# A two-layer graph network on one core: the mask's diagonal block is made on POOL a tile ahead and copied in, and DVE no longer raises the diagonal

## The chip, the cores and the metric

The kernel runs on one core of a Trainium2 chip. The metric is the device time of one execution in microseconds (us), the median of several runs. One further execution is recorded by the hardware profiler; all rows below are of that one.

## The reference

The input x is 4096 x 256; adj is 4096 x 4096 with entries 0 or 1. The first layer is attention with 8 heads of width 64, masked by the adjacency:

```python
eye = jnp.eye(n)
adj = jnp.maximum(adjacency_matrix, eye)
scores = jnp.einsum('hqk,hmk->hqm', q, k) * kd ** (-0.5)
scores = scores + IDENTITY_BIAS * eye - MASK_VAL * (1.0 - adj)   # 0.01 and 1e16
att = jax.nn.softmax(scores, axis=-1)
return jnp.einsum('hqm,hmk,hko->qo', att, v, Wo)
```

Its output is added to x and layer-normalised. The second layer takes the mean of the neighbours by adj, two linear maps and a relu, adds its input and normalises again. The change touches only the mask of the first layer: every node counts as its own neighbour, and its own score gets 0.01 more.

## The kernel before

The rows are cut into 32 tiles of 128. After the projections (to about 190 us) the attention runs tile by tile and head by head, 256 heads in all, to about 2550 us; the second layer follows. A head's 4096 scores are computed in four chunks of 1024 columns. The five engines each run a program of their own, written out by hand in slots: slot (t, h) does for several heads at once what is due, and counting semaphores order the engines against each other.

- TensorE (PE): in slot (t, h) it transposes and multiplies with the values for head h, and computes the scores of head h + 2 (scores, line 534). There are two score banks, each for one chunk, so the scores of a chunk wait until DVE has read the chunk two before (masked_ready, line 531).
- DVE: add_mask (line 955) adds the mask to the scores of head h + 2 and takes the maximum of the chunk, four times a head; low (line 967) makes the low half of the transposed probabilities. For the first head of a tile, line 947 waits until the chunk of the tile's mask is written.
- ScalarE (ACT): the exponentials (line 758), the high halves (line 770), and the half-precision plane of chunk 2 (line 765).
- POOL: in slot (t, h) it makes the half-precision plane of chunk 3 for head h + 1 (plane_high, line 448) and the low planes of chunks 3 and 2 (plane_low, line 454). It also writes the next tile's mask (write_mask, line 442): adj - 1, times 1e16, from the landing buffer. Chunk 0 is written in slot 5 between the two low planes, chunks 1 and 2 behind them, chunk 3 in slot 6 between the two low planes.
- SP issues the DMAs in a fixed order: the transposes of the planes (lines 314 and 318), the loads of the adjacency pieces (load_piece, line 264), the q loads (line 281), and the loads and stores of y_tile. The piece of chunk 3 is issued in slot 5, since it shares its landing place with chunk 0.

The mask is one buffer, addmask, 128 x 4096 in float32. The diagonal of tile t lies in columns 128 t to 128 t + 127, so in chunk 0 for tiles 0 to 7, chunk 1 for 8 to 15, chunk 2 for 16 to 23 and chunk 3 for 24 to 31. Before the first head of a tile adds that chunk, DVE raises the diagonal: raise_diagonal (line 940) takes the maximum of the 128 x 128 block and diag_floor, which POOL made once at the start (lines 431 and 433), with 0.01 on the diagonal and a very low number elsewhere. The chunk is a constant of the program, so DVE's loop over the tiles is cut in four (line 1040), one for each chunk.

The helper wait_apart is a wait followed by a no-op, so that the wait is an instruction of its own.

Of the kernel before, what the change touches and what calls it, by code (L numbers as in the profile page):

```python
# [5 lines left out]
P = 128  # L6
# [4 lines left out]
MASK_VAL = 1e16  # L11
# [10 lines left out]
def gnn_two_layers(nc, x, adj, Wks, Wqs, Wvs, Wo, W_neigh, b_neigh, W_self, b_self, out):  # L22
# [37 lines left out]
    with ExitStack() as ctx:  # L60
        def sb(name, shape, dt):
            return ctx.enter_context(nc.sbuf_tensor(name, shape, dt))
# [17 lines left out]
        diag_floor = sb("diag_floor", [P, P], F32)  # L80
# [99 lines left out]
        def head(t, h, k):  # L180
# [20 lines left out]
        projected, y_added, diag_raised = sem("projected"), sem("y_added"), sem("diag_raised")  # L201
# [24 lines left out]
        std1_ready, out_ready = sem("std1_ready"), sem("out_ready")  # L226

        adj_rows = adj.rearrange("(t p) m -> t p m", p=P)
        x_rows = x.rearrange("(t p) d -> t p d", p=P)
        scratch_rows = scratch.rearrange("(t p) d -> t p d", p=P)  # L230
        out_rows = out.rearrange("(t p) d -> t p d", p=P)
# [16 lines left out]
        def _(sp):  # L248
# [14 lines left out]
            def load_piece(t, c):  # L263
                sp.dma_start(landing[:, c % 3, :], adj_rows[t][:, c * CHUNK:(c + 1) * CHUNK]).then_inc(piece_loaded[c], 16)

            for c in range(NC):
                if c == 3:
                    sp.wait_ge(mask_ready, 1)
                load_piece(0, c)
# [57 lines left out]
                sp.dma_start(y_tile[:, :], x_rows[t + 1]).then_inc(xtile_loaded, 16)  # L327

            def next_q(t, part):
                sp.wait_ge(scores_ready, (t * H + (part + 1) * HH) * NC)  # L330
                load_q(t + 1, part)

            def slot(t, h):
                g1, h1, _ = head(t, h, 1)
                g2, _, _ = head(t, h, 2)
                in_tiles = later(t, 0)
                more = in_tiles and (not isinstance(t, int) or t + 1 < T)
                if live(g1):
                    cross_low(g1, h1, 1)
                    cross_high(g1, 0)  # L340
                    cross_low(g1, h1, 0)
                if h == 5 and more:
                    next_piece(t + 1, 3)
                if h == 7 and in_tiles and (not isinstance(t, int) or t + 2 < T):
                    next_piece(t + 2, 0)
                if h == 0 and more:
                    next_piece(t + 1, 1)
                if h == 1 and more:
                    next_piece(t + 1, 2)
                if h == 3 and later(t, 1):  # L350
# [71 lines left out]
        @block.gpsimd  # L422
        def _(pool):
            pool.memset(ident[:, :], 0.0).then_inc(const_step, 1)
            pool.wait_ge(const_step, 1)
            pool.affine_select(out=ident[:, :], in_=ident[:, :], compare_op=ALU.not_equal, fill=1.0,
                               base=0, pattern=[[-1, P]], channel_multiplier=1).then_inc(const_ready, 1)
            pool.wait_ge(const_ready, 1)


            pool.memset(diag_floor[:, :], LOWEST).then_inc(const_step, 1)
            pool.wait_ge(const_step, 2)
            pool.affine_select(out=diag_floor[:, :], in_=diag_floor[:, :], compare_op=ALU.not_equal,
                               fill=IDENTITY_BIAS, base=0, pattern=[[-1, P]], channel_multiplier=1
                               ).then_inc(const_ready, 1)

            def write_mask(t, c):
# [12 lines left out]

            def plane_low(g, h, i):
                wait_apart(pool, plane_high_ready[i], g + 1)
                first = CROSS[i] * CHUNK
                pool.tensor_tensor(low_plane(h, i), prob[:, h % 2, first:first + CHUNK], high_plane[:, i, :],  # L454
                                   ALU.subtract).then_inc(plane_low_ready[i], 1)

            for c in range(NC):
                write_mask(0, c)

            def slot(t, h):  # L460
                g1, h1, _ = head(t, h, 1)
                more = later(t, 0) and (not isinstance(t, int) or t + 1 < T)
                if live(g1):
                    plane_high(g1, h1)
                    plane_low(g1, h1, 1)
                if h == 5 and more:
                    write_mask(t + 1, 0)
                if h == 6 and more:
                    write_mask(t + 1, 3)
                if live(g1):  # L470
                    plane_low(g1, h1, 0)
                if h == 5 and more:
                    write_mask(t + 1, 1)
                    write_mask(t + 1, 2)
# [430 lines left out]
        def _(dve):  # L905
# [85 lines left out]
            def slot(t, h, diagonal=None):  # L991
# [5 lines left out]
                def masked(c):  # L997
                    if h2 == 0 and c == diagonal:
                        raise_diagonal(t2, c)
                    add_mask(g2, h2, t2, c)  # L1000

                if live(g1):
                    max_of_row(g1, h1)
                if live(gb):
                    keep_head(gb, hb, tb)
                if h == 2 and later(t, 1):
                    y_stats(t - 1)
                if live(g):
                    low(g, 0)
                if live(g2):  # L1010
                    masked(0)
                if live(g):
                    low(g, 1)
                    low(g, 2)
                    sum_row(g, h)
                if live(g2):
                    masked(1)
                if live(g):
                    invert_sum(g, h)
                if h == 2 and later(t, 1):  # L1020
                    y_aggr(t - 1)
                if h == 3 and later(t, 1):
                    y_keep(t - 1)
                if live(g):
                    low(g, 3)
                if live(g2):
                    masked(2)
                if h == 1 and later(t, 1):
                    add_output(t - 1)
                if live(g2):  # L1030
                    masked(3)

            dve.wait_ge(const_ready, 2)
            slot(-1, H - 2, 0)
            slot(-1, H - 1)
            for h in range(H):
                slot(0, h, 0)

            for c in range(NC):
                with dve.Fori(max(c * T // NC - 1, 1), (c + 1) * T // NC - 1) as t:  # L1040
                    for h in range(H):
                        slot(t, h, c)
            for h in range(H):
                slot(T - 1, h)
            slot(T, 0)
# [148 lines left out]
```

## Time and profile before

| | us |
|---|---|
| median of 3 runs | 2915.1 (2913.5 to 2917.3) |
| the profiled execution | 2916.4 |
| its span from the first to the last instruction | 2914.6 |
| busy: TensorE | 2853.4 |
| busy: DVE | 2302.2 |
| busy: ScalarE | 2285.7 |
| busy: POOL | 1490.6 |

PE is TensorE's matmul side. In the rows of a timeline the columns are start (us), length (us; from the first start to the last end where several are merged), engine, line, operation, what is written and read, the shapes, and how many instructions the row merges; in brackets stands how long the engine was idle before it, and what released it. A view of waits gives for one engine its instruction, the one that it waited for, the us in total, how often, and the longest.

### The profile page before, as it was taken

The page shows a single profiled execution, that of the slowest core. Times are in us where ns is not written, and L with a number is a line of the kernel's source. Part 1 is how long each engine was busy: PE and PEld are TensorE (multiplying, and loading weights), DVE is VectorE, ACT ScalarE, POOL GpSimd, SP SyncE. Part 2 cuts the span into 40 slices and gives each one's busy share as a digit, 9 for nine tenths or more (in the row PEclk, how much of TensorE's full clock was granted, in tenths as well). Part 3 has the DMA queues.
Part 4 walks back from the last instruction along what each step waited for, and adds up shares of the span by engine and source line. Part 5 has one row for each costly group of instructions (what it writes and reads, how often), then busy time and mean ns, then how long its engine had stood idle before and what let it go on. Part 6 is the DMA issues. An engine that isn't in the chain of part 4 may idle for free.

```text
span 2914.6 us, 81852 instructions
## 1 busy us (share of the span) xinstructions
PE 2853.4 (98%) x27656; PEld 2097.4 (72%) x27656; DVE 2302.2 (79%) x4839; ACT 2285.7 (78%) x3970; POOL 1490.6 (51%) x904
## 2 busy tenths in 40 slices
PE   8999999999999999999999999999999999999999
PEld 4447777777777777777777777777777777745555
DVE  2368888888888888888888888888888888845555
ACT  3258888888888888888888888888888888845654
POOL 0016666666666666666666666666666666500000
PEclk9999999999999999999999999999999999999999
DMA  6628877777777777777777777777777777655674
GB/s 196 152 54 156 151 156 155 156 155 155 153 151 151 151 153 152 151 153 153 155 155 155 156 156 156 157 152 151 150 147 150 151 153 154 123 185 190 262 262 153
DMA packets 1206276, 460.88 MB, mean 158 GB/s; under 512 B 1161936, under 2 KB 1183696, under 8 KB 1200080
## 3 DMA queue, kind: packets, MB, share of 16 engines
q1 hardware_dynamic: 1206224, 460.23, 72.0%
q8 instruction: 27, 0.44, 0.1%
q14 instruction: 25, 0.20, 0.0%
HBM read 166.46 MB, written 16.78 MB: 63 GB/s over the span
## 4 chain that ended last, share of the span: by engine, by line
PE 86%; SPq 4%; DMA 3%; DVE 2%; issue 2%; POOL 2%; ACT 1%; DVEq 0%; POOLq 0%; ACTq 0%
PE banks L534 26%; PE banks L565 14%; PE banks L574 13%; PE banks L554 13%; PE banks L701 8%; PE banks L509 4%; PE banks L591 2%; PE banks L690 2%; PE banks L669 2%; SPq L318 2%; DMA flank<-in_adj_dram 2%; PE banks L518 1%; SPq L314 1%; DVE addmask L940 1%; POOL prob L454 1%
## 5 line engine op out<-in xcount | busy, mean ns | idle before, releaser
L955 DVE CUSTOM_DVE_ANT_0 prob<-banks,addmask 128x1024 f32<-128x1024 f32 x1024 | 1245.5, 1219 | 256.7 <-PE banks L534 166.6
L758 ACT ACTIVATE prob<-prob,neg_max 128x1024 f32<-128x1024 f32 x1024 | 1168.4, 1153 | 25.1 <-DVE neg_max L962 24.6
L454 POOL TENSOR_TENSOR prob<-prob,flank 128x1024 f16<-128x1024 f32 x512 | 1095.6, 2140 | 128.5 <-ACT flank L765 88.3
L448 POOL CAST flank<-prob 128x1024 f16<-128x1024 f32 x256 | 265.3, 1036 | 868.5 <-ACT prob L758 865.3
L967 DVE TENSOR_TENSOR probT<-banks,probT 128x512 f16<-128x512 f32 x1024 | 676.0, 681 | 31.5 <-ACT probT L770 31.5
L534 PE MATMUL banks<-kstack,q_hi 128*128 128x512 f16 x2048 | 609.4, 379 | 30.2 <-DVE chunk_max L955 28.3
L534 PE MATMUL banks<-kstack,q_lo 128*128 128x512 f16 x2048 | 609.1, 379 | 0.0
L565 PEld LDWEIGHTS banks<-vstack,probT 128*128 128x128 f16 x8192 | 510.7, 98 | 127.4 <-issue 10.3
L565 PE MATMUL banks<-vstack,probT 128*128 128x128 f16 x8192 | 583.8, 219 | 3.2 <-DVE probT L967 2.7
L770 ACT ACTIVATE probT<-banks 128x512 f16<-128x512 f32 x1024 | 555.1, 597 | 33.5 <-PE banks L554 1.0
L574 PE MATMUL banks<-vstack,crossT 128*128 128x128 f16 x8192 | 541.8, 219 | 4.0 <-DMA crossT<-prob 4.0
L574 PEld LDWEIGHTS banks<-vstack,crossT 128*128 128x128 f16 x8192 | 500.9, 98 | 57.8 <-DMA crossT<-prob 5.1
L554 PE MATMUL banks<-ident,prob 128*128 128x128 f32 x4096 | 534.4, 273 | 1.5 <-ACT prob L758 1.5
L554 PEld LDWEIGHTS banks<-ident,prob 128*128 128x128 f32 x4096 | 438.9, 140 | 1.9 <-ACT prob L758 1.7
L534 PEld LDWEIGHTS banks<-kstack,q_lo 128*128 128x128 f16 x2048 | 200.4, 98 | 241.7
L776 ACT ACTIVATE row_low<-banks,inv_sum 128x64 f32<-128x64 f32 x256 | 80.3, 314 | 259.1 <-PE banks L565 259.1
L765 ACT ACTIVATE flank<-prob 128x1024 f16<-128x1024 f32 x256 | 271.5, 1061 | 2.2 <-DMA crossT<-prob 2.2
L534 PEld LDWEIGHTS banks<-kstack,q_hi 128*128 128x128 f16 x2048 | 177.0, 98 | 101.3 <-DVE chunk_max L955 39.9
L701 PE MATMUL banks<-vstack 128*128 128x512 f16 x1024 | 241.2, 379 | 0.0
L758 ACT ACTIVATION_READ_ACCUMULATOR prob<-prob,neg_max 128x1 f32 x1024 | 208.7, 204 | 0.0
L442 POOL TENSOR_SCALAR addmask<-flank 128x1024 f32<-128x1024 f32 x128 | 132.8, 1046 | 58.5 <-DMA flank<-in_adj_dram 55.8
L701 PEld LDWEIGHTS banks<-vstack 128*128 128x128 f16 x1024 | 95.0, 98 | 91.6
(80 smaller groups left out, 1594.8 us busy)
## 6 DMA issues: line engine op xcount, KB each, us to landing
flank<-in_adj_dram SPq DMA_DIRECT2D x128, 512.0 KB, 4.3
addmask<-in_adj_dram SPq DMA_DIRECT2D x16, 2048.0 KB, 7.6
flank<-in_adj_dram SPq DMA_DIRECT2D x16, 2048.0 KB, 9.6
q_planes<-vstack SPq DMA_DIRECT2D x8, 1024.0 KB, 5.9
q_hi<-q_planes SPq DMA_DIRECT2D x128, 64.0 KB, 2.4
q_lo<-q_planes SPq DMA_DIRECT2D x128, 64.0 KB, 2.3
kstack<-vstack SPq DMA_DIRECT2D x16, 512.0 KB, 8.1
crossT<-flank SPq DMA_TRANSPOSE x512, 3.3
```

The source lines that it names most:

```text
L448: pool.tensor_copy(high_plane[:, 1, :], prob[:, h % 2, 3 * CHUNK:N]).then_inc(plane_high_ready[1], 1)
L454: pool.tensor_tensor(low_plane(h, i), prob[:, h % 2, first:first + CHUNK], high_plane[:, i, :], ALU.subtract).then_inc(plane_low_ready[i], 1)
L534: mm = pe.matmul(score_ps[c % 2][:, b, :], q[:, h, :], kstack[:, h, c * CHUNK + b * SUB:c * CHUNK + (b + 1) * SUB], start=(part == 0), sto ...
L554: mm = pe.transpose(bank_of(s)[:, b * P:(b + 1) * P], prob[:, h % 2, m * P:(m + 1) * P], ident[:, :])
L565: mm = pe.matmul(av_ps, probT[:, s % NPT, b, part, :], vstack[:, h, s * BS + b, :], start=(s == 0 and b == 0 and part == 0), stop=(s == 2 ...
L574: mm = pe.matmul(av_ps, crossT[:, i, part, b, :], vstack[:, h, CROSS[i] * CB + b, :], start=False, stop=False)
L701: mm = pe.matmul(banks[:, 4 + i, :], adjT[i][:, m * P:(m + 1) * P], gsplit[:, m].rearrange("p s d -> p (s d)"), start=(m == 0), stop=(m == ...
L758: act.activation(cols, cols, ACT.Exp, bias=neg_max[:, h % 2:h % 2 + 1], accum_out=chunk_sum[:, h % 2, c:c + 1]).then_inc(exp_ready, 1)
L765: act.activation(high_plane[:, 0, :], prob[:, h % 2, 2 * CHUNK:3 * CHUNK], ACT.Copy).then_inc(plane_high_ready[0], 1)
L770: act.activation(probT[:, s % NPT, :, 0, :], bank_of(s).rearrange("p (b q) -> p b q", b=BS), ACT.Copy).then_inc(hi_ready, 1)
L955: dve.tensor_tensor_reduce(prob[:, h % 2, cols], score_ps[c % 2].rearrange("p b n -> p (b n)"), addmask[:, cols], 1.0, LOWEST, ALU.add, AL ...
L967: dve.tensor_tensor(probT[:, s % NPT, :, 1, :], bank_of(s).rearrange("p (b q) -> p b q", b=BS), probT[:, s % NPT, :, 0, :], ALU.subtract). ...
```

## The change

Once per tile SP loads the diagonal 128 x 128 block of adj into a buffer of its own, diag_mask, in its slot 2 of the tile before (load_diagonal, behind a wait for the four mask chunks of the current tile, after which the buffer is free). In its slot 4 POOL, ahead of that slot's plane_high, turns it into the finished mask block with five operations on 128 x 128 (mask_diagonal), with a wait for itself between those that depend on each other. When POOL then writes the chunk that holds the diagonal, it writes the whole chunk as before, waits for that, and copies diag_mask over the block; mask_ready counts the copy. POOL's loop over the tiles is now cut in four, DVE's is one again, and raise_diagonal and diag_floor are gone. SP's wait ahead of the q loads becomes a wait_apart. For the first tile the block is loaded ahead of the adjacency pieces and made ahead of the first mask.

```diff
+            def load_diagonal(t):
+                sp.dma_start(diag_mask[:, :], adj_blocks[t, t]).then_inc(diag_loaded, 16)
...
-                sp.wait_ge(scores_ready, (t * H + (part + 1) * HH) * NC)
+                wait_apart(sp, scores_ready, (t * H + (part + 1) * HH) * NC)
...
+                if h == 2 and more:
+                    wait_apart(sp, mask_ready, (t + 1) * NC)
+                    load_diagonal(t + 1)
...
+            def mask_diagonal(t):
+
+                wait_apart(pool, diag_loaded, 16 * t + 16)
+                pool.tensor_scalar(diag_mask[:, :], diag_mask[:, :], -1.0, MASK_VAL, ALU.add, ALU.mult
+                                   ).then_inc(diag_step, 1)
+                wait_apart(pool, diag_step, 6 * t + 1)
+                pool.tensor_scalar(diag_bias[:, :], diag_mask[:, :], IDENTITY_BIAS, None, ALU.max
+                                   ).then_inc(diag_step, 1)
+                wait_apart(pool, diag_step, 6 * t + 2)
+                pool.tensor_tensor(diag_bias[:, :], diag_bias[:, :], ident[:, :], ALU.mult).then_inc(diag_step, 1)
+                pool.affine_select(out=diag_mask[:, :], in_=diag_mask[:, :], compare_op=ALU.not_equal, fill=0.0,
+                                   base=0, pattern=[[-1, P]], channel_multiplier=1).then_inc(diag_step, 1)
+                wait_apart(pool, diag_step, 6 * t + 4)
+                pool.tensor_tensor(diag_mask[:, :], diag_mask[:, :], diag_bias[:, :], ALU.add
+                                   ).then_inc(diag_step, 1)
+
+            def write_mask(t, c, diagonal):
                 wait_apart(pool, piece_loaded[c], 16 * t + 16)
                 if later(t, 1):
                     wait_apart(pool, masked_ready, (t * H - 1) * NC + c + 1)
                 cols = slice(c * CHUNK, (c + 1) * CHUNK)
-                pool.tensor_scalar(addmask[:, cols], landing[:, c % 3, :], -1.0, MASK_VAL, ALU.add, ALU.mult).then_inc(mask_ready, 1)
+                mask = pool.tensor_scalar(addmask[:, cols], landing[:, c % 3, :],
+                                          -1.0, MASK_VAL, ALU.add, ALU.mult)
+                if c == diagonal:
+                    mask.then_inc(diag_step, 1)
+                    wait_apart(pool, diag_step, 6 * t + 6)
+                    pool.tensor_copy(addmask[:, t * P:(t + 1) * P] if isinstance(t, int) else
+                                     addmask[:, bass.ds(t * P, P)], diag_mask[:, :]).then_inc(mask_ready, 1)
+                else:
+                    mask.then_inc(mask_ready, 1)
...
+                if h == 4 and more:
+                    mask_diagonal(t + 1)
...
-            with pool.Fori(0, T - 1) as t:
-                for h in range(H):
-                    slot(t, h)
+            for c in range(NC):
+                with pool.Fori(max(c * T // NC - 1, 0), (c + 1) * T // NC - 1) as t:
+                    for h in range(H):
+                        slot(t, h, c)
...
-            def raise_diagonal(t, c):
-                wait_apart(dve, mask_ready, t * NC + c + 1)
-                here = addmask[:, bass.ds(t * P, P)]
-                dve.tensor_tensor(here, here, diag_floor[:, :], ALU.max).then_inc(diag_raised, 1)
-                wait_apart(dve, diag_raised, t + 1)
```

## Rows read from the trace of the kernel before

**Rows 1.** The page, section 1: busy us, share of the span, instructions.

```profile
PE 2853.4 (98%) x27656; PEld 2097.4 (72%) x27656; DVE 2302.2 (79%) x4839; ACT 2285.7 (78%) x3970; POOL 1490.6 (51%) x904
```

**Rows 2.** TensorE's waits, 705 to 1300 us, then 1940 to 2480.

```profile
PE banks L534 <- DVE chunk_max L955: 12.7, 8, 1.6
...
PE banks L534 <- DVE chunk_max L955: 13.9, 8, 2.2
```

**Rows 3.** Line 940 alone: ns min/median/max, first and last start.

```profile
L940 DVE TENSOR_TENSOR addmask<-addmask,diag_floor x32: 281/1288/2100, 190.9 to 2472.3; 128x128 f32 x30, 128x128 f32<-128x128 f32 x2
```

**Rows 4.** Timeline of a tile whose diagonal is in chunk 1.

```profile
1286.72 0.59 PE L534 MATMUL banks<-kstack,q_hi 128*128 128x512 f16 x2
...
1290.19 2.13 POOL L454 TENSOR_TENSOR prob<-prob,flank 128x1024 f16<-128x1024 f32 x1
...
1290.38 2.09 DVE L940 TENSOR_TENSOR addmask<-addmask,diag_floor 128x128 f32 x1
...
1292.89 1.23 DVE L955 CUSTOM_DVE_ANT_0 prob<-banks,addmask 128x1024 f32<-128x1024 f32 x1 [0.42 <-DVE addmask L940]
...
1294.18 0.61 PE L534 MATMUL banks<-kstack,q_hi 128*128 128x512 f16 x2 [1.59 <-DVE chunk_max L955]
...
1297.27 0.59 PE L534 MATMUL banks<-kstack,q_hi 128*128 128x512 f16 x2
```

**Rows 5.** Timelines of POOL, DVE and TensorE, a chunk-3 tile.

```profile
2096.76 1.04 POOL L442 TENSOR_SCALAR addmask<-flank 128x1024 f32<-128x1024 f32 x1 [0.77 <-DMA flank<-in_adj_dram]
2097.77 2.14 POOL L454 TENSOR_TENSOR prob<-prob,flank 128x1024 f16<-128x1024 f32 x1
...
2098.00 2.06 DVE L940 TENSOR_TENSOR addmask<-addmask,diag_floor 128x128 f32 x1 [0.95 <-POOL addmask L442]
2100.48 1.23 DVE L955 CUSTOM_DVE_ANT_0 prob<-banks,addmask 128x1024 f32<-128x1024 f32 x1 [0.42 <-PE banks L534]
...
2099.16 0.59 PE L534 MATMUL banks<-kstack,q_hi 128*128 128x512 f16 x2
...
2101.77 0.61 PE L534 MATMUL banks<-kstack,q_hi 128*128 128x512 f16 x2 [1.58 <-DVE chunk_max L955]
...
2109.89 0.59 PE L534 MATMUL banks<-kstack,q_hi 128*128 128x512 f16 x2
```

**Rows 6.** Line 967 alone: ns min/median/max.

```profile
L967 DVE TENSOR_TENSOR probT<-banks,probT x1024: 656/681/693, 203.6 to 2549.4; 128x512 f16<-128x512 f32 x171
```

**Rows 7.** TensorE's timeline, a chunk-2 tile: first scores, two heads.

```profile
1651.37 0.59 PE L534 MATMUL banks<-kstack,q_hi 128*128 128x512 f16 x2
...
1660.16 0.59 PE L534 MATMUL banks<-kstack,q_hi 128*128 128x512 f16 x2
```

**Rows 8.** One stretch: PE, PEld, DVE, ACT, POOL busy, granted clock, DMA.

```profile
2176.00:2189.00 13.00, 12.18 (x112) 9.52 (x113) 10.61 (x24) 9.59 (x17) 5.56 (x4) 0.87 0.67 135
```

**Rows 9.** Timelines of DVE and POOL, a chunk-0 tile.

```profile
630.14 1.22 DVE L955 CUSTOM_DVE_ANT_0 prob<-banks,addmask 128x1024 f32<-128x1024 f32 x1 [0.97 <-POOL addmask L442]
...
628.74 1.04 POOL L442 TENSOR_SCALAR addmask<-flank 128x1024 f32<-128x1024 f32 x1 [0.93 <-DMA flank<-in_adj_dram]
```

**Rows 10.** POOL's timeline at the start: its first select.

```profile
1.19 0.29 POOL L426 TENSOR_SCALAR_AFFINE_SELECT ident<-ident 128x128 f32<-128x128 f32 x1 [0.24 <-POOL ident L424]
```

**Rows 11.** POOL's timeline where a piece landed late.

```profile
337.09 1.05 POOL L442 TENSOR_SCALAR addmask<-flank 128x1024 f32<-128x1024 f32 x1 [2.20 <-DMA flank<-in_adj_dram]
```

**Rows 12.** SP's timeline: the issue of the piece of chunk 3.

```profile
624.23 0.35 SPq L264 DMA_DIRECT2D flank<-in_adj_dram  x1
```

**Rows 13.** POOL, SP and TensorE at slot 4: one head's plane.

```profile
606.91 1.04 POOL L448 CAST flank<-prob 128x1024 f16<-128x1024 f32 x1 [3.07 <-ACT prob L758]
...
610.31 1.23 SPq L318 DMA_TRANSPOSE crossT<-prob  x1
...
616.03 1.06 PE L574 MATMUL banks<-vstack,crossT 128*128 128x128 f16 x16
```

**Rows 14.** The page, section 6: DMA issues, their count, median us to landing.

```profile
crossT<-prob SPq DMA_TRANSPOSE x512, 3.2
```

More of the change, by code:

```diff
@@ L79, in gnn_two_layers @@
         row_low = sb("row_low", [P, KD], F32)
-        diag_floor = sb("diag_floor", [P, P], F32)
+        diag_mask = sb("diag_mask", [P, P], F32)
+        diag_bias = sb("diag_bias", [P, P], F32)
         ident = sb("ident", [P, P], F32)
@@ L200, in gnn_two_layers @@
             sem("row_low_ready"), sem("att_done"), sem("att_turned"), sem("attT_ready"))
-        projected, y_added, diag_raised = sem("projected"), sem("y_added"), sem("diag_raised")
+        projected, y_added = sem("projected"), sem("y_added")
+        diag_loaded, diag_step = sem("diag_loaded"), sem("diag_step")
         sum_ready, inv_ready = sem("sum_ready"), sem("inv_ready")
@@ L228, in gnn_two_layers @@
         adj_rows = adj.rearrange("(t p) m -> t p m", p=P)
+        adj_blocks = adj.rearrange("(t p) (u q) -> t u p q", p=P, q=P)
         x_rows = x.rearrange("(t p) d -> t p d", p=P)
@@ L264, in load_piece @@
                 sp.dma_start(landing[:, c % 3, :], adj_rows[t][:, c * CHUNK:(c + 1) * CHUNK]).then_inc(piece_loaded[c], 16)
+            def load_diagonal(t):
+                sp.dma_start(diag_mask[:, :], adj_blocks[t, t]).then_inc(diag_loaded, 16)
+            load_diagonal(0)
             for c in range(NC):
@@ L428, in _ @@
             pool.wait_ge(const_ready, 1)
[L431 to L437, printed above, removed]
+            def mask_diagonal(t):
[13 more added lines that the diff above has]
+            def write_mask(t, c, diagonal):
                 wait_apart(pool, piece_loaded[c], 16 * t + 16)
@@ L455, in plane_low, with slot @@
                                    ALU.subtract).then_inc(plane_low_ready[i], 1)
+            mask_diagonal(0)
             for c in range(NC):
-                write_mask(0, c)
-            def slot(t, h):
+                write_mask(0, c, 0)
+            def slot(t, h, diagonal=None):
                 g1, h1, _ = head(t, h, 1)
                 more = later(t, 0) and (not isinstance(t, int) or t + 1 < T)
+                if h == 4 and more:
+                    mask_diagonal(t + 1)
                 if live(g1):
@@ L466, in slot @@
                 if h == 5 and more:
-                    write_mask(t + 1, 0)
+                    write_mask(t + 1, 0, diagonal)
                 if h == 6 and more:
-                    write_mask(t + 1, 3)
+                    write_mask(t + 1, 3, diagonal)
                 if live(g1):
@@ L472, in slot @@
                 if h == 5 and more:
-                    write_mask(t + 1, 1)
-                    write_mask(t + 1, 2)
+                    write_mask(t + 1, 1, diagonal)
+                    write_mask(t + 1, 2, diagonal)
             slot(-1, H - 1)
-            with pool.Fori(0, T - 1) as t:
-                for h in range(H):
-                    slot(t, h)
+            for c in range(NC):
+                with pool.Fori(max(c * T // NC - 1, 0), (c + 1) * T // NC - 1) as t:
+                    for h in range(H):
+                        slot(t, h, c)
             for h in range(H):
@@ L989, in add_output, with slot @@
                 dve.tensor_tensor(y_tile[:, :], bank_of(2)[:, 0:D], y_tile[:, :], ALU.add).then_inc(y_added, 1)
-            def slot(t, h, diagonal=None):
+            def slot(t, h):
                 gb, hb, tb = head(t, h, -1)
@@ L995, in slot @@
                 g2, h2, t2 = head(t, h, 2)
[L997 to L1000, printed above, removed]
                 if live(g1):
@@ L1010, in slot @@
                 if live(g2):
-                    masked(0)
+                    add_mask(g2, h2, t2, 0)
                 if live(g):
@@ L1016, in slot @@
                 if live(g2):
-                    masked(1)
+                    add_mask(g2, h2, t2, 1)
                 if live(g):
@@ L1026, in slot @@
                 if live(g2):
-                    masked(2)
+                    add_mask(g2, h2, t2, 2)
                 if h == 1 and later(t, 1):
@@ L1030, in slot @@
                 if live(g2):
-                    masked(3)
-            dve.wait_ge(const_ready, 2)
-            slot(-1, H - 2, 0)
+                    add_mask(g2, h2, t2, 3)
+            slot(-1, H - 2)
             slot(-1, H - 1)
             for h in range(H):
[L1037 to L1042, printed above, removed]
+                slot(0, h)
+            with dve.Fori(1, T - 1) as t:
+                for h in range(H):
+                    slot(t, h)
             for h in range(H):
```

## The prediction, made before the changed kernel ran

> **What bounds the kernel now.** I began with the busy shares of the page: TensorE is at 98% of the span, and no other engine is over 79% [rows 1]. So a DVE instruction that goes is worth its time only where TensorE waited for it. Next I read TensorE's waits by stretch. From 705 to 1300 us there are eight, 12.7 us in all, and from 1940 to 2480 us eight more, 13.9 us; between those two stretches the same view has none [rows 2]. Eight is the number of tiles whose diagonal lies in one chunk: chunk 1 in the first stretch, chunk 3 in the second. Each wait is for DVE's masked maximum (line 955).
>
> Then I looked for what makes DVE late. The 32 raises at line 940 all touch 128x128, yet take from 0.28 to 2.10 us [rows 3]. The timeline tells why: in a chunk-1 tile POOL's subtraction (line 454) runs from 1290.19 to 1292.32, the raise starts inside it at 1290.38 and ends 0.15 us behind it, and TensorE then idles 1.59 us [rows 4]. In chunk 3 the raise starts 0.23 us after the start of such a subtraction and takes 2.06 us [rows 5]. In chunks 0 and 2 it misses the subtraction or meets only its end, and TensorE doesn't wait. The raise is the only DVE instruction of this stage with two large SBUF operands; those with one operand in PSUM keep one length (line 967: 656 to 693 ns over 1024) whatever POOL does [rows 6]. The Trainium skill (SBUF — State Buffer, "SBUF: two separate sides") says that DVE and GpSimd share a port pair, locked for a whole instruction, which a DVE operation with two SBUF inputs needs; the 2.1 us against 0.28 us agree.
>
> **What goes.** A head with no stall takes 8.79 us from one first score to the next (1651.37 to 1660.16), the head with the stall 10.55 us (1286.72 to 1297.27): 1.76 us, of which the view of waits shows 1.59; so it misses 0.17 a stall [rows 4, 7]. Chunk 1: 12.7 + 8 x 0.17 = 14.1 us [rows 2]. In chunk 3 the head takes 10.73 us (2099.16 to 2109.89) with an idle time of 1.58, so 0.37 is missed: 13.9 + 8 x 0.37 = 16.9 us [rows 2, 5]. The longest of these stalls, of 2.2 us, is followed by 13 us at a mean granted clock of 0.87, that is a few us at the lower level (1.2 GHz), which cost 0.13 x 13 = 1.7 us [rows 8]. Everything that could go: 14.1 + 16.9 + 1.7 = 32.7 us. In chunks 0 and 2 the raise delays nobody, so that its going (with its two waits and no-ops) brings 0; the two operations that built diag_floor stand ahead of the first data: 0.
>
> **What comes back in chunk 3.** There the maximum needs the mask that POOL writes last. It may start 0.36 us after the write ends (629.78 to 630.14 in a chunk-0 tile) [rows 9]. With the copy it waits longer: one handover of POOL to itself, 0.24 us, and a 128x128 copy. The trace has no such copy; a one-input POOL operation on 128x128 takes 0.29 us at its start, and 1.04 us on 128x1024 [rows 9, 10]. These are the ends; I take 0.29, the same shape. In the chunk-3 tile shown the mask write ends at 2097.80 [rows 5]; with the copy it is complete at 2098.33, and the maximum starts 0.36 later, at 2098.69 instead of 2100.48: 1.8 us sooner. A chunk-3 tile loses 16.9 / 8 = 2.1 us on average, so each gives 1.8 and keeps 0.3: 8 x 1.8 = 14.4 us go, and 2.5 of the 16.9 stay. With them goes the clock's 1.7, for it fell right behind a stall. With a copy of 1.04 us 6 us more would stay.
>
> **What else stays late.** That last mask write waits for its piece of adjacency: POOL idles 0.93 us before it in an ordinary tile, and 2.20 us in a tile whose piece came late [rows 9, 11]. DVE waits for it in turn, 0.97 us, and TensorE just doesn't. In chunk 1 the raise's own stall gave that landing 1.76 us of room; now those eight tiles join the ordinary ones. Between 1300 and 1940 us ordinary tiles cost nothing; a late piece costs 2.20 - 0.93 = 1.3 us or so. From 0 to 8 x 1.3; I take one late piece among the eight tiles, rounded down to 1.0 us, since the view is empty there. Two edits can move the issue of the piece itself (at 624.23) [rows 12]: the added no-op in SP's wait ahead of the q loads, one slot before it, and, in chunk 0, the copy ahead of the subtraction that the last transpose before the issue reads. A no-op has no row; two waits with theirs and a handover take DVE 0.42 us behind the raise [rows 4], so one is worth 0 to 0.2 us. From 0 to 30 x 0.2 = 6 us; I take 0.05 a tile, 1.5 us, for TensorE has some room left in an ordinary tile. In chunks 1 and 2 the copy stands behind the subtraction, and what comes next on POOL waited for ScalarE anyway.
>
> **The five operations of POOL a tile ahead.** Queued behind them is POOL's cast of the next head, for which SP's transposes and then TensorE wait. One-input operations at 0.29 us (three), two-input ones at 0.43 us (two: 2.14 us at 1024 columns, brought down to 128 with a fixed part of 0.18 us, as the pair 1.04 and 0.29 gives), and four waits, each a handover of up to 0.24 us: 0.87 + 0.86 + 0.96 = 2.7 us [rows 5, 9, 10]. POOL idles 3.07 us right there, waiting for ScalarE [rows 13]. Behind that stands more cover: the transpose issued at 610.31 lands by the median 3.2 us later, at 613.5, and TensorE takes it at 616.03, 2.5 us spare [rows 13, 14]. Cost 0. If each took its 1024-column time, 3 x 1.04 + 2 x 2.14 + 0.96 = 8.4 us, TensorE would wait 8.4 - 3.07 - 2.5 = 2.8 us in each of 31 tiles, 87 us. The nearest row by shape is the short one, so I keep this end for a rival. The DMA of the block (64 KB, once a tile) is issued two slots ahead; such an issue holds SP 0.35 us [rows 12], and what is queued behind it are the transposes of one head, with the same 2.5 us to spare: 0. The work before the first tile lies 160 us ahead of its use: 0. Four loops on POOL instead of one: DVE has the same four now, and between 1300 and 1940 us, where two of its loops begin, TensorE has no wait; 0, at most some 3 us a change.
>
> **Sum.** 14.1 (chunk 1) + 14.4 (chunk 3) + 1.7 (clock) - 1.0 - 1.5 = 27.7 us. The profiled execution took 2916.4 us (span 2914.6 and 1.8 around it) and would take 2888.7; the median of the runs, 2915.1, lies 1.3 us under it, so by the median 2887.4, put at 2887.5 us.
>
> **The rivals.**
> 1. POOL becomes the late one in chunk 3, and late pieces meet the chunk-1 tiles. For it: the maximum already waits for POOL's last mask in ordinary tiles [rows 9]. If chunk 3 keeps half of its 16.9 us and chunk 1 0.5 us a tile, and the moved issue costs its 3 us, the gain is 14.1 + 8.4 + 1.7 - 4 - 3 = 17 us: 2898 us. Chance 0.12.
> 2. The raise isn't what holds TensorE, and another wait ends at the same place. Against it: the maximum starts 0.42 us behind the raise, and TensorE's idle time ends 0.06 us behind the maximum's end [rows 4]. It would give 2910 to 2915 us. Chance 0.04.
> 3. Slower: the five operations outlast their cover. From 3.07 + 2.5 = 5.6 us on every tile stalls; past 5.6 + 27.7/31 = 6.5 us it outweighs the gain. At 8.4 us: 2887.5 + 87 = 2975 us. Against it: a mask select right behind a memset started 0.24 us later and took 0.29 us [rows 10]. Chance 0.05. A way to such a length is a select whose code has to be fetched again in each tile, since nothing else in the loop uses it. The Trainium skill (GPSIMD Engine Reference, "Instruction dispatch") says that the first call to a freshly loaded GpSimd kernel costs about 6 us more; paid once a tile it would be this rival, paid once it is nothing. Rows 10 show no such wait at the select's first use.
> 4. More is gained than the sum says, down to 2882 us, if nothing stays late. Chance 0.05.
>
> The forecast (2883 to 2894 us) keeps 0.74: its lower end is the sum with nothing lost on the way, its upper end has the SP issue at its 6 us or the copy at its 1.04 us. For 8 in 10 I add rival 4 and most of rival 1: 2882 to 2899 us. A change of under 0.2% (5.8 us) can't be told from none. Faster by more: 0.90 (forecast, rivals 1 and 4, less a little for their tails); within 0.2%: 0.04; slower: 0.06.
>
> **What the new profile would show.** Right: TensorE's waits for line 955 fall from some 27 us in the two stretches to under 4; chunk-1 heads take 8.8 us again; chunk 3 keeps 0.1 to 0.5 us in the same head; POOL's busy time rises by some 32 x 2.0 us and its waits for ScalarE fall by about 31 x 2.7 us; the clock stays at its upper level. Wrong: POOL's block operations over 0.5 us each, TensorE waiting for transposes once a tile, a last mask that comes over 1 us later, or stalls of the old size in chunk 1 with no raise in the trace.

## The result, and the profile after

| | before | after |
|---|---|---|
| median, us | 2914.6 (2913.5 to 2917.3) | 2884.9 (2883.7 to 2887.5) |
| span of the profiled execution | 2914.6 | 2881.9 |
| attention, first score to last score | 2344.9 | 2315.8 |

The changed kernel takes 0.990 of the time before (95% interval 0.989 to 0.991), 29.7 us less; 2887.5 us had been predicted. (The median before is that of four runs, taken with the changed kernel's.) The attention alone, from the first scores of its first head to the last scores of its last, gives 29.1 us. The page of the changed kernel, section 1, answers to [rows 1]; below it stands POOL's cast of a plane, with its idle time and what ended it:

```profile
PE 2846.1 (99%) x27656; PEld 2092.6 (73%) x27656; DVE 2260.5 (78%) x4807; ACT 2285.3 (79%) x3970; POOL 1561.1 (54%) x1094
...
L476 POOL CAST flank<-prob 128x1024 f16<-128x1024 f32 x256 | 265.4, 1037 | 750.6 <-ACT prob L791 747.2
```

POOL is busy 70.5 us longer. In the two stretches that answer to [rows 2], 690 to 1275 us and 1910 to 2450 us, the view of TensorE's waits is empty. How long a head takes, first score to first score, is read from TensorE's timeline: a chunk-1 tile (1057.02 to 1065.80), then the same chunk-3 tile and head as in [rows 5] (2081.52 to 2090.65).

```profile
1057.02 0.59 PE L567 MATMUL banks<-kstack,q_hi 128*128 128x512 f16 x2
...
1065.80 0.38 PE L567 MATMUL banks<-kstack,q_hi 128*128 128x512 f16 x1
...
2081.52 0.59 PE L567 MATMUL banks<-kstack,q_hi 128*128 128x512 f16 x2
...
2090.65 0.59 PE L567 MATMUL banks<-kstack,q_hi 128*128 128x512 f16 x2
```

The chunk-1 head takes 8.78 us in place of 10.55. The chunk-3 head takes 9.13 in place of 10.73, and is still 0.35 us too long. The same distances over all tiles give the sums by which the runs below are read: the us that heads take beyond the undisturbed length (8.78; 9.22 and 10.51 for the two that carry the projection) are, in tiles 8 to 15 and 24 to 30, 14.2 and 17.1 before, 0.4 and 2.8 after. Tiles 3 to 7 and 16 to 23 have 0.4 and 0.9 before, 0.2 and 1.0 after.

The new instructions, from the views of diag_mask and diag_bias (durations in ns, min/median/max):

```profile
L444 POOL TENSOR_SCALAR diag_mask<-diag_mask x32: 287/297/307, 23.5 to 2418.5; 128x128 f32<-128x128 f32 x32
L451 POOL TENSOR_SCALAR_AFFINE_SELECT diag_mask<-diag_mask x32: 290/292/292, 25.0 to 2420.1; 128x128 f32<-128x128 f32 x32
L454 POOL TENSOR_TENSOR diag_mask<-diag_mask,diag_bias x32: 452/457/460, 25.5 to 2420.5; 128x128 f32<-128x128 f32 x32
L467 POOL COPY addmask<-diag_mask x32: 289/290/292, 27.4 to 2444.1; 128x128 f32 x31, 128x128 f32<-128x128 f32 x1
...
L447 POOL TENSOR_SCALAR diag_bias<-diag_mask x32: 523/525/528, 23.9 to 2419.0; 128x128 f32<-128x128 f32 x32
L450 POOL TENSOR_TENSOR diag_bias<-diag_bias,ident x32: 452/454/457, 24.6 to 2419.6; 128x128 f32<-128x128 f32 x32
```

And POOL's timeline through them in slot 4, which answers to [rows 13]:

```profile
1111.07 0.31 POOL L444 TENSOR_SCALAR diag_mask<-diag_mask 128x128 f32<-128x128 f32 x1
1111.53 0.53 POOL L447 TENSOR_SCALAR diag_bias<-diag_mask 128x128 f32<-128x128 f32 x1 [0.15 <-POOL diag_mask L444]
1112.20 0.46 POOL L450 TENSOR_TENSOR diag_bias<-diag_bias,ident 128x128 f32<-128x128 f32 x1
1112.61 0.29 POOL L451 TENSOR_SCALAR_AFFINE_SELECT diag_mask<-diag_mask 128x128 f32<-128x128 f32 x1
1113.05 0.46 POOL L454 TENSOR_TENSOR diag_mask<-diag_mask,diag_bias 128x128 f32<-128x128 f32 x1
1114.17 1.04 POOL L476 CAST flank<-prob 128x1024 f16<-128x1024 f32 x1 [0.67 <-ACT prob L791]
```

The chain takes 1113.51 - 1111.07 = 2.44 us, and 0.67 us of idle time is left behind it. The cast starts when it did before: 6.50 us ahead of TensorE's first score of head 7, by the median over tiles 9 to 30, in both kernels.

In the chunk-3 tile of [rows 5], POOL and DVE now do this:

```profile
2079.34 1.04 POOL L462 TENSOR_SCALAR addmask<-flank 128x1024 f32<-128x1024 f32 x1 [0.99 <-DMA flank<-in_adj_dram]
2080.59 0.29 POOL L467 COPY addmask<-diag_mask 128x128 f32 x1 [0.21 <-POOL addmask L462]
2080.85 2.14 POOL L482 TENSOR_TENSOR prob<-prob,flank 128x1024 f16<-128x1024 f32 x1
2081.24 1.23 DVE L982 CUSTOM_DVE_ANT_0 prob<-banks,addmask 128x1024 f32<-128x1024 f32 x1 [1.82 <-POOL addmask L467]
```

The copy is complete 0.50 us behind the mask write, and DVE, which waits 1.82 us for it, starts 0.36 us later.

### The profile page after: what moved, and what is told of

The parts are those of the page before. It is cut to its first block, busy times and chain, and to the rows that moved or that the text cites. A ratio compares the mean times of both kernels' runs of the same rounds, so it can differ in the third digit from the quotient of the medians.

```text
span 2881.9 us, 82413 instructions
## 1 busy us (share of the span) xinstructions
PE 2846.1 (99%) x27656; PEld 2092.6 (73%) x27656; DVE 2260.5 (78%) x4807; ACT 2285.3 (79%) x3970; POOL 1561.1 (54%) x1094
## 4 chain that ended last, share of the span: by engine, by line
PE 93%; SPq 2%; DMA 2%; ACT 1%; POOL 1%; issue 1%; DVE 0%; POOLq 0%; DVEq 0%; ACTq 0%
PE banks L567 29%; PE banks L598 15%; PE banks L607 15%; PE banks L587 14%; PE banks L734 8%; PE banks L542 4%; PE banks L723 2%; PE banks L702 2%; PE banks L624 2%; PE banks L551 1%; SPq L325 1%; DMA flank<-in_adj_dram 1%; SPq L321 1%; POOL prob L482 1%; PE banks L616 0%
```

## The experiments

The numbers in brackets behind a time are its ratio to the kernel before and the 95% interval of that ratio. A time without them (one operand, the four longer chains, the last run) is that of a single execution; there the argument goes by its trace.

**Only the raise away.** The kernel before with this edit, the diagonal left as adj has it:

```diff
                 def masked(c):
-                    if h2 == 0 and c == diagonal:
-                        raise_diagonal(t2, c)
                     add_mask(g2, h2, t2, c)
```

> The kernel before without the raise (the diagonal of the mask is left as it is in adj; POOL does nothing new). Theory A: the raise cost time only through the 16 stalls of chunks 1 and 3, and what the changed kernel still loses in chunk 3 (2.7 us) is its copy. Then the chunk-1 heads take 8.8 us, the chunk-3 heads are too long by less than 0.15 us, and the time is 2.5 to 3 us under that of the changed kernel: some 2882 us. Theory B: POOL's new work and SP's new load cost more than that somewhere else in the tile. Then this kernel is 5 us or more under the changed one: 2880 us or less.

Measured: 2881.2 us (0.989, 0.987 to 0.991), 3.7 us under the changed kernel. Tiles 8 to 15 keep 0.4 us and tiles 24 to 30 0.5 us. So all the work that the change adds on POOL and SP costs some 4 us, most of it the 2.3 us of chunk 3. The total lies between the 3 us of theory A and the 5 us of B and can't tell them well. The heads can: in tiles 3 to 23 they are 1.4 us too long here and 1.6 us in the changed kernel, so nothing is lost there. Theory A stands.

**No copy.** The changed kernel without the copy (the five operations and the load remain; the diagonal is left out). The wait for the finished block moves ahead of the write of chunk 0:

```diff
-                                   ).then_inc(diag_step, 1)
+                                   ).then_inc(diag_step, 2)
...
+                if c == 0:
+                    wait_apart(pool, diag_step, 6 * t + 6)
...
-                if c == diagonal:
-                    mask.then_inc(diag_step, 1)
-                    wait_apart(pool, diag_step, 6 * t + 6)
-                    pool.tensor_copy(addmask[:, t * P:(t + 1) * P] if isinstance(t, int) else
-                                     addmask[:, bass.ds(t * P, P)], diag_mask[:, :]).then_inc(mask_ready, 1)
-                else:
-                    mask.then_inc(mask_ready, 1)
+                mask.then_inc(mask_ready, 1)
```

> The changed kernel without POOL's copy of the block into the mask and the wait ahead of it (the diagonal is left out; the five operations a tile ahead and the load remain). Theory A: the 0.3 to 0.46 us that the chunk-3 heads are too long come from handover and copy (0.5 us) ahead of DVE's wait, and go: 2.5 us less than the changed kernel, 2882 us, the same as without any of POOL's work. Rival: they come from the landing of the last adjacency piece, which the changed kernel moved: they stay, and so does the time, 2885 us.

Measured: 2883.2 us (0.990, 0.988 to 0.991), where the changed kernel had 2884.9. The total can't tell 2 us well; the chunk-3 tiles can: 0.7 us in place of 2.8. So the copy and its handover are what makes those heads late, given when the last adjacency piece comes; an earlier piece makes up for them too, as the early loads of q show below.

**One SBUF operand.** The kernel before:

```diff
-                dve.tensor_tensor(here, here, diag_floor[:, :], ALU.max).then_inc(diag_raised, 1)
+                dve.tensor_scalar(here, here, LOWEST, None, ALU.max).then_inc(diag_raised, 1)
```

> The kernel before with the raise at its place but with a constant for its second operand (the maximum of the block and -3e38, which changes nothing, so the diagonal is left out): one operand from SBUF in place of two. Theory A, the wait is for POOL's two-operand subtraction and needs two SBUF operands on DVE: the raise takes 0.2 to 0.35 us everywhere, the chunk-1 stalls of 1.6 us are gone (14 us), the chunk-3 ones shrink to 0.3 to 0.5 us a tile, and the time is near 2885 us. Rival: each DVE instruction that reads and writes SBUF in this form is held until POOL's ends (the two-column copy of line 934 took 0.84 us): the raise stays at 2.1 us and the time at 2914 us.

Measured: 2911.0 us. The view of line 940, and POOL's and DVE's timelines in a chunk-1 tile:

```profile
L940 DVE TENSOR_SCALAR addmask<-addmask x32: 215/1228/2029, 190.0 to 2466.9; - x30, 128x128 f32<-128x128 f32 x2
...
1213.13 2.14 POOL L454 TENSOR_TENSOR prob<-prob,flank 128x1024 f16<-128x1024 f32 x1
...
1213.32 2.03 DVE L940 TENSOR_SCALAR addmask<-addmask  x1
1215.77 1.22 DVE L955 CUSTOM_DVE_ANT_0 prob<-banks,addmask 128x1024 f32<-128x1024 f32 x1 [0.42 <-DVE addmask L940]
```

My reason for the stall was too narrow, and the rival is right: this operation has one SBUF operand and a constant, and is held all the same, until 0.08 us behind POOL's subtraction. The chunk-1 tiles keep 13.7 us and the chunk-3 tiles 14.6. The Trainium skill (SBUF — State Buffer, "Who interferes with whom") names, beside two SBUF inputs, copy, cast and tensor_scalar as operations that can take the shared ports in a two-port mode; this run agrees, and so does the two-column copy at line 934 of the kernel before (0.84 us by the median, its end 0.02 to 0.03 us behind that of a subtraction; 0.17 us in the one use that met nothing). The prediction had given only half of that rule. Nor is every DVE operation between SBUF places held. In the kernel before, the sum of a row and the reciprocal of that sum read and write SBUF while POOL is at work, here during the subtraction and the mask write that start at 1290.19 and 1293.40:

```profile
1290.32 0.15 DVE L972 TENSOR_REDUCE row_sum<-chunk_sum 128x1 f32<-128x4 f32 x1
...
1294.04 0.16 DVE L976 RECIPROCAL inv_sum<-row_sum 128x1 f32<-128x1 f32 x1
```

Over 256 uses each, they take 144 to 150 ns and 156 to 164 ns. A raise with its second operand in PSUM wasn't tried.

**The raise earlier.** The kernel before, with the raise of chunk 1 ahead of the addition of chunk 0:

```diff
-                    if h2 == 0 and c == diagonal:
-                        raise_diagonal(t2, c)
+                    if h2 == 0 and diagonal is not None and c == max(diagonal - 1, 0) and diagonal < 2:
+                        raise_diagonal(t2, diagonal)
+                    if h2 == 0 and diagonal is not None and c == diagonal and diagonal >= 2:
+                        raise_diagonal(t2, diagonal)
```

> The kernel before with the raise of chunk 1 moved ahead of the mask addition of chunk 0, some 2.4 us earlier, where POOL writes the mask and no subtraction runs; chunk 3 as it was. Theory A, it is the meeting that costs: that raise takes 0.3 to 0.6 us, the chunk-1 stalls go, 14 us less: 2900 us, and chunk 3 keeps its 17 us. Rival, what costs is DVE's load in that head: about the same stall remains and the time stays at 2914 us.

Measured: 2908.1 us (0.998, 0.997 to 0.999). The stall is smaller and in another place. POOL's, DVE's and TensorE's timelines in a chunk-1 tile:

```profile
1280.35 2.04 POOL L442 TENSOR_SCALAR addmask<-flank 128x1024 f32<-128x1024 f32 x2
...
1281.59 0.95 DVE L940 TENSOR_TENSOR addmask<-addmask,diag_floor 128x128 f32 x1 [0.51 <-POOL addmask L442]
1283.05 1.23 DVE L955 CUSTOM_DVE_ANT_0 prob<-banks,addmask 128x1024 f32<-128x1024 f32 x1 [0.51 <-DVE addmask L940]
...
1284.94 0.62 PE L565 MATMUL banks<-vstack,probT 128*128 128x128 f16 x8 [0.83 <-DVE probT L967]
```

The raise now meets the second of two mask writes, a one-input operation of POOL, and ends 0.15 us behind it, as it did behind the subtraction [rows 4]. A head loses 1.0 us in place of 1.76: 8.1 us in the eight tiles where I had expected none. So it isn't the subtraction alone: the raise waits for the rest of a mask write too. The trace of the kernel before had shown that already: the raises of tiles 1 to 7 take 0.52 us and end 0.14 us behind a mask write. The meeting isn't the whole loss here, though: in front of the raise DVE idles 0.51 us for the mask of chunk 1 itself, which it now needs sooner. How much of the 1.0 us is which, no run shows. Chunk 3 kept its 16.8 us.

**A longer chain on POOL.** The changed kernel with 4 or 8 more operations (later 1 and 2) behind the five:

```diff
+                wait_apart(pool, diag_step, 6 * t + 5)
+                for k in range(4):
+                    pool.tensor_tensor(diag_bias[:, :], diag_bias[:, :], ident[:, :], ALU.mult).then_inc(pad_step, 1)
+                    wait_apart(pool, pad_step, 4 * t + k + 1)
```

> The changed kernel with four more 128x128 two-operand operations in a row behind POOL's five (they change a buffer that is not read again): at 0.45 us and 0.15 us of handover each, the chain goes from 2.4 to 4.8 us. By the prediction's cover (3.07 us of POOL's idle time and 2.5 us until TensorE takes the transposes, 5.6 us) no time is added: 2885 us. If the cover were only POOL's idle time, each of the 31 tiles would lose 1.7 us: 2938 us.

> The same with eight more: a chain of 7.2 us. By the prediction's cover of 5.6 us each tile stalls 1.6 us: 2885 + 50 = 2935 us, with TensorE waiting for the transposes of one head a tile. If the cover were only POOL's idle time: 4.1 us a tile, 3012 us. If much deeper: 2885 us.

Measured: 2953.4 and 3029.7 us, 68 and 144 us more than the changed kernel. Both are far past what the cover of the prediction allows. SP's timeline shows why, first the changed kernel, from the transpose of the plane that POOL casts behind the chain to the issue of the last adjacency piece, then three rows of the chain of four, from the second transpose on:

```profile
1115.64 1.24 SPq L321 DMA_TRANSPOSE crossT<-flank  x1
1117.57 1.23 SPq L325 DMA_TRANSPOSE crossT<-prob  x1
1119.01 1.23 SPq L321 DMA_TRANSPOSE crossT<-flank  x1
1120.33 1.30 SPq L325 DMA_TRANSPOSE crossT<-prob  x1
1121.94 0.34 SPq L334 DMA_DIRECT2D y_tile<-in_x_dram  x1
1122.59 1.40 SPq L288 DMA_DIRECT2D q_hi<-q_planes  x2
1124.17 1.29 SPq L288 DMA_DIRECT2D q_lo<-q_planes  x2
1125.78 1.27 SPq L321 DMA_TRANSPOSE crossT<-flank  x1
1127.14 1.27 SPq L325 DMA_TRANSPOSE crossT<-prob  x1
1128.63 1.23 SPq L321 DMA_TRANSPOSE crossT<-flank  x1
1129.95 1.29 SPq L325 DMA_TRANSPOSE crossT<-prob  x1
1131.56 0.35 SPq L267 DMA_DIRECT2D flank<-in_adj_dram  x1
```

```profile
1144.40 1.24 SPq L326 DMA_TRANSPOSE crossT<-prob  x1
...
1156.80 1.29 SPq L326 DMA_TRANSPOSE crossT<-prob  x1
1158.40 0.35 SPq L268 DMA_DIRECT2D flank<-in_adj_dram  x1
```

From the second transpose (1117.57) on, no row starts more than 0.32 us behind the end of the one before. With the chain of four the distance from that transpose to the piece is the same 14.0 us (13.99 and 14.00): everything behind a late transpose is issued late by as much, the piece with it. In the chain of four TensorE then waits, from 400 to 2450 us, 27.2 us in 28 waits for DVE's maximum, and 13.0 us in 48 waits for the transposes queued behind the piece.

**The edge.**

> The changed kernel with one more operation in POOL's chain: 2.4 us becomes 3.0, while the profile of the changed kernel shows 0.68 us of POOL's idle time left. Theory A, the cover is that idle time and nothing behind it: still no loss, 2885 us. Were the edge sharper: some us more.

> Two more: 3.6 us, so that the cast comes 0.5 us late. Theory A: the 0.5 us goes through SP's queue to the last mask, and TensorE has 0.1 to 0.4 us of room in a tile: a loss of 0.1 to 0.5 us a tile, 3 to 15 us: 2888 to 2900 us. By the cover of the prediction (5.6 us): 2885 us.

Measured: 2895.3 and 2913.2 us, 10 and 28 us more. Both expectations missed. The one more operation with its last wait took 1.0 us rather than 0.6, so that the cast came 0.33 us late; with two it came 0.93 us late, not 0.5, and TensorE's room of 0.1 to 0.4 us didn't show. Over tiles 9 to 30 the four chains stand in a row (medians of the start times against TensorE's first score of head 7; the mean loss of a tile from the first-score distances):

| operations added | cast late, us | piece issued late, us | loss a tile, us |
|---|---|---|---|
| 1 | 0.33 | 0.33 | 0.40 |
| 2 | 0.93 | 0.92 | 0.97 |
| 4 | 2.14 | 2.14 | 2.22 |
| 8 | 4.51 | 4.50 | 4.64 |

Each us that the cast comes late costs about a us a tile. (In the chain of eight the granted clock is 0.995 over the attention, against 1.00 in the changed kernel; that is some 12 of its 144 us.) The cover that the prediction counted behind POOL's idle time is there, but only for the plane's own transposes. By the medians over the same tiles TensorE takes them 2.5 us after they landed in the kernel before and in the changed kernel, and 0.3 us after in the chain of four; with eight it waits 1.9 us for them. So of the 2.2 us a tile that the chain of four costs, at most 0.16 us is lost in the head whose own transposes are late; the rest is lost by what stands behind them in SP's queue. In the chain of eight both show in TensorE's waits from 400 to 2450 us, transposes first:

```profile
PE banks L612 <- DMA crossT<-prob: 66.9, 85, 2.0
PE banks L572 <- DVE chunk_max L987: 25.5, 26, 1.6
```

**The piece one transpose earlier.** If the piece is what is late, issue it sooner:

```diff
                     cross_high(g1, 0)
-                    cross_low(g1, h1, 0)
                 if h == 5 and more:
                     next_piece(t + 1, 3)
+                if live(g1):
+                    cross_low(g1, h1, 0)
```

> The changed kernel with the load of the next tile's last adjacency piece issued one transpose earlier in SP's slot 5. Theory A: what is still late in the chunk-3 heads (2.7 us) and, now and then, in other tiles (about 3 us, chunk 0 most) is the last mask write, which waits for that piece. Issued 1.3 us earlier, it lands before POOL has finished the plane ahead of it; POOL's wait for the piece goes, and DVE's with it. Then 3 to 5 us less than the changed kernel, near 2881 us. Rival: the delayed transpose of that head is needed just as soon: TensorE waits for it, and the time is the same or over 2885 us.

Measured: 2924.2 us (1.003, 1.002 to 1.005): 39 us slower than the changed kernel, for the rival's reason. POOL's wait for the piece did go (the view of its waits from 400 to 2450 us has none on that DMA), but TensorE now waits for the transpose that stands behind it. First TensorE's waits in that stretch, then this transpose's time to land (us, min/median/max of one), both of the kernel with the earlier piece:

```profile
PE banks L608 <- DMA crossT<-prob: 35.8, 28, 1.6
...
DMA to landing us min/median/max: 5.1/5.1/5.1
```

and the same transpose in the changed kernel:

```profile
DMA to landing us min/median/max: 3.2/3.2/3.2
```

It was issued 0.7 us later and took 1.9 us longer, 0.46 us behind the issue of 512 KB on the same queue. The transposes of the changed kernel that follow such a load show the same: issued 0.9 us behind it they take 4.4 to 5.4 us to land, 3.8 us behind it 3.1.

**The changed kernel again**, beside it:

> The changed kernel once more beside the one with the earlier piece, to compare with: 2885 us, chunk-3 heads 0.3 to 0.5 us too long, TensorE's waits the same. The time outside the attention may differ by some us with the granted clock between the two layers; if the 3 us by which the changed kernel was faster there came from the change, it is so here again.

Measured: 2885.3 us (0.990, 0.989 to 0.992). The attention took 2314.0 us, and the chunk-3 tiles were 2.5 us too long. Its profiled span, 2883.2 us, is 1.3 longer than the first one although its attention is 1.8 shorter; from the last scores to the end it takes 378.2 us where the first profile has 375.4 (and the kernel before 378.4), and the granted clock differs between the layers. Seventy us across that place, in the kernel before, the changed kernel, and the changed kernel again:

```profile
2530.00:2600.00 70.00, 60.13 (x370) 38.18 (x368) 33.36 (x88) 37.18 (x82) 10.62 (x6) 0.90 0.71 203
```

```profile
2510.00:2580.00 70.00, 60.30 (x307) 34.39 (x308) 32.14 (x91) 34.83 (x83) 5.31 (x3) 0.98 0.61 185
```

```profile
2510.00:2580.00 70.00, 61.00 (x287) 35.14 (x285) 29.92 (x84) 32.78 (x78) 5.31 (x3) 0.90 0.56 179
```

The 3 us by which the first profile of the changed kernel gained outside the attention are not the change's.

**Half of q loaded a slot earlier.** Not the piece, but what stands in front of it:

```diff
+                if h == 3 and more:
+                    next_q(t, 0)
                 if h == 3 and later(t, 1):
                     store_tile(t - 1)
...
-                if h == 4 and more:
-                    next_q(t, 0)
```

> The changed kernel with the loads of the first half of q (four DMAs, 2.8 us of SP's time) issued in SP's slot 3 in place of slot 4. Theory A: from slot 4's transposes to the issue of the last adjacency piece SP works without a gap, so that piece is late because of what stands ahead of it. With the q loads out, the piece is issued when POOL's subtraction allows, 0.3 to 0.5 us sooner, and the last mask with it: the chunk-3 heads lose the 0.3 to 0.5 us that they are too long (2.7 us in all), other tiles some tenths: 2 to 4 us less than the changed kernel, near 2882 us. Rival, the landing time alone sets it: no difference, 2885 us.

Measured: 2880.0 us (0.988, 0.987 to 0.990), 5 us under the changed kernel, in all of its runs (2879.6 to 2882.3 against 2883.7 to 2887.5): the fastest version of this study. SP's timeline at the piece:

```profile
1127.51 1.23 SPq L325 DMA_TRANSPOSE crossT<-prob  x1
1129.05 0.34 SPq L267 DMA_DIRECT2D flank<-in_adj_dram  x1
```

The piece is issued 0.55 us sooner (median, tiles 9 to 30). In tiles 3 to 30 the heads are 0.3 us too long in all, where the changed kernel has 4.3; in chunk 3, with the copy still there, 0.1 in place of 2.8. In the chunk-3 tile DVE still waits for POOL's copy, but 0.98 us in place of 1.82:

```profile
2076.25 0.29 POOL L467 COPY addmask<-diag_mask 128x128 f32 x1 [0.21 <-POOL addmask L462]
2076.89 1.23 DVE L982 CUSTOM_DVE_ANT_0 prob<-banks,addmask 128x1024 f32<-128x1024 f32 x1 [0.98 <-POOL addmask L467]
```

**Both.** The chain of four with the early q loads:

> The same early q loads, with the chain of 4.8 us of the earlier run on POOL (which cost 68 us over the changed kernel, 2.2 us a tile). Theory A, the late cast cost that much because SP's queue has no gap behind it and carries the lateness to the piece: with 2.8 us of gap made, nearly all comes back: 2885 to 2897 us (TensorE may still wait 0 to 0.4 us a tile for the late transposes themselves). Rival, the lateness reaches TensorE through POOL's own order or through the transposes: it stays at 2940 to 2955 us.

Measured: 2888.0 us, in place of 2953.4. The cast is 2.1 us late as before, and the piece is not late (issued 0.5 us ahead of the changed kernel's). Against the early loads alone (2880.0 us) the chain costs 8 us, where it cost 68 without them. So the lateness reached TensorE through SP's queue, but for those 8 us. The attention has 5.8 of them, 5.6 in the heads whose own transposes are late (8.94 us in place of 8.78); the rest lies outside the attention, where two profiles of the same kernel differed by 3 us.

## Why the prediction was right, and where it wasn't

- **The stalls of chunks 1 and 3 go: right.** Of 14.1 us in chunk 1, 13.8 went (1.0 had been kept back, 0.4 stayed). In chunk 3, tiles 24 to 30, 14.3 of 17.1 us went, the low clock behind the long stall included, and the last tile gave about 1.4 more: 15.7 against the 14.4 + 1.7 of the sum.
- **Chunk 3 keeps the copy: right in mechanism and size.** 2.5 us were put, 2.8 (and 2.5 in the second profile) stayed; without the copy 0.7. It is late only together with the piece: with q loaded sooner and the copy in place 0.1 stayed. The copy took the 0.29 us of its nearest row, the handover 0.21.
- **The 1.5 us for SP's added no-op and the copy in chunk 0: too much.** The piece is issued 0.08 us later than before (median of tiles 9 to 30), and tiles 3 to 7 and 16 to 23 together are no longer than before (1.2 us too long against 1.3).
- So the sum, 27.7 us, was short by 1.4 against the attention's 29.1, by these terms: 0.7 too much kept in chunk 1, 1.5 for SP, less some tenths in chunk 3 and in the first tiles. The rest of the measured 29.7 lies within the scatter.
- **The chain on POOL, 2.7 us in 3.07: right (2.44), but one operation was off:** the maximum with one constant takes 0.53 us, not 0.29. Handovers of 0.15 us in place of 0.24 made up for it, which was luck.
- **Why it holds: partly wrong.** The cause given was a DVE instruction with two SBUF operands that meets POOL's two-input subtraction. One operand is enough for the tensor_scalar form, and a one-input operation of POOL holds the raise too, in chunk 0 of the kernel before as well, where the prediction read only that the raise misses the subtraction. For this change it made no difference, since the raise went altogether; for the alternatives it does.
- **The step that failed: "behind that stands more cover", 2.5 us until TensorE takes the transposes.** I followed the late cast to its own reader, where the 2.5 us are, and stopped there. SP is one queue, with nothing free between slot 4's transposes and the last adjacency piece, and the piece has no room. So rival 3 was nearer than I had it: not 6.5 us of chain but 0.7 us more than the 2.44 begins to cost, and two more operations (28 us) all but end the gain. Its chance of 0.05 rested on a cover that the longer path doesn't have; the 0.4 us between my 2.7 and 3.07 was all the margin there was. The cost of 0 came true by that margin, not by the 2.5 us behind it.
- **Rivals 1 and 2** didn't come: chunk 1 kept 0.4 us in place of 4, and with the raise its stalls went. The reload of POOL's code for the select didn't come either: 292 ns at most in 32 uses.

## What to carry to other kernels

An elementwise instruction of DVE between two SBUF places (here a tensor_tensor, a tensor_scalar and a copy, all in float32) cost its own length or the rest of the POOL operation that it met, whichever was longer; look for such instructions whose length varies, and take them to another engine, or to a time when POOL is idle. When work is put into an engine's idle time, count on that idle time alone as its cover, unless you have followed the late result through every queue behind it (here SP's, in its order) and not only to its own reader. Where a queue is full, move what can be issued sooner, not the transfer that is late: loading q a slot earlier won 5 us, moving the late piece ahead of a transpose lost 39.

## What the runs showed of the hardware

- A tensor_scalar in float32 on DVE, one SBUF operand, was held 2.03 us by a POOL operation that it met, against 0.22 us at its shortest; a tensor_tensor was held by a one-input POOL operation too (0.95 us against 0.28), and a copy of two columns by a subtraction (0.84 us against 0.17). They ended 0.08, 0.14 to 0.15, and 0.02 to 0.03 us behind it. A tensor_reduce and a reciprocal between SBUF places kept their 0.15 and 0.16 us.
- POOL's operations on 128x128 in float32: copy 0.29, select 0.29, two constants 0.30, one constant 0.53, two operands 0.46 us; from one to a dependent next 0.15 to 0.24 us.
- A DMA transpose issued 0.46 us behind a load of 512 KB on one queue landed in 5.1 us in place of 3.2; issued 3.8 us behind one, in 3.1.
- By the median such a transpose held SP's queue for 1.24 to 1.28 us, and the load of 512 KB for 0.36 us.
